# First norm, router and gates moved into the output projection and the experts' first slots

### Which function is being tuned?

```python
x = layernorm(x + attention(x))      # 32 heads, decayed linear attention; ends in gate * rmsnorm(attn) @ out_w.T
x = layernorm(x + experts(x))        # below
...                                  # state-space layer, then retrieval, each followed by a norm

def experts(flat):                   # 2048 tokens
    shared = sum over 2 of relu(flat @ w1 + b1) @ w2 + b2
    scores = sigmoid(flat @ centroids.T) + bias          # 16 routed experts
    vals, idx = top_k(scores, 4)
    gating = zeros.at[idx].set(vals); gating /= clip(gating.sum(-1), 1e-8)
    routed = sum over 16 of gating[:, e] * (relu(flat @ w1[e] + b1[e]) @ w2[e] + b2[e])
    return flat + shared + routed
```

### What was edited?

The norm phase and the router phase are gone. For token blocks 0 to 2 their work is done in the projection while the next token block is multiplied: `turn_x`, `score` and `turn_gates` on TensorE, `roots`, `copy_x`, `squash` and `store_gates` on ScalarE, `aggregate`, `normalize` and `choose` on VectorE, each after a fixed pair. For block 3 it is done in slots 2 to 10 of the experts' phase, with exponentials in place of the sigmoid and the root. The experts' weights are loaded in five chunks from the start of the experts' phase, and GpSimd cuts all 25 tiles there.

```diff
--- before.py
+++ after.py
...
-def layernorm_phase(nc, M, out=None, stats_ready=True):
...
+class Router:
+    def choose(self, then, now):
+        nc, score, kept, total, g = self.nc, self.score, self.kept, self.total, self.g
+        shape = [P, self.TPB, ROUTED]
+        then(nc.vector.tensor_tensor(score[:, :, :], score[:, :, :], self.bias[:, :].unsqueeze(1).broadcast_to(shape),
+                                     ALU.add))
+        now()
+        for t in range(self.TPB):
+            last = nc.vector.max(self.top[:, t, :], score[:, t, :])
+        then(last)
+        now()
+        then(nc.vector.tensor_tensor(kept[:, :, :], score[:, :, :],
+                                     self.top[:, :, TOP_K - 1:TOP_K].broadcast_to(shape), ALU.is_ge))
+        now()
+        then(nc.vector.tensor_tensor(kept[:, :, :], kept[:, :, :], score[:, :, :], ALU.mult))
+        now()
+        then(nc.vector.tensor_reduce(total[:, :], kept[:, :, :], AX.X, ALU.add))
+        now()
+        then(nc.vector.tensor_scalar(total[:, :], total[:, :], 1e-8, None, ALU.max))
+        now()
+        then(nc.vector.reciprocal(total[:, :], total[:, :]))
+        now()
+        return nc.vector.tensor_tensor(g[:, :, 0:ROUTED], kept[:, :, :], total[:, :].unsqueeze(2).broadcast_to(shape),
+                                       ALU.mult)
+    def product(self, to, M, i):
+        for t in range(self.TPB):
+            at = (i * self.TPB + t) * P
+            for c in range(KD):
+                last = self.nc.tensor.matmul(to[:, t * ROUTED:(t + 1) * ROUTED], M.xT[:, c, at:at + P],
+                                             self.cent[:, c, 0:ROUTED], start=(c == 0), stop=(c == KD - 1))
+        return last
...
 def projection_phase(nc, M, D, G, squares_sum):
...
-        woH = M.xL[:, :, :].rearrange("p k t -> p (k t)").rearrange("p (a d) -> p a d", a=PAIRS)
+        woH = s.sb("woH", [P, PAIRS, DM], FP32R)
...
+        x_bank = ps_sum[KD:2 * KD]
+        PE_FLIP, PE_TURN, PE_SCORE = 2, 8, 11
+        DVE_SCALE, DVE_ADD, DVE_NORM, DVE_CHOOSE = 2, 5, 9, 15
+        ACT_ROOT, ACT_COPY, ACT_SCORE, ACT_GATE = 8, 11, 14, 4
...
+                def turn_x(i):
+                    for t in range(BLK // P):
+                        if i and t % 2 == 0:
+                            pe.wait_ge(*((squashed, i) if t == 0 else (g_copied, i)))
+                        pe.wait_ge(normed, i * (BLK // P) + t + 1)
+                        for c in range(KD):
+                            last = nc.tensor.transpose(
+                                x_bank[t // 2][:, c * DM + (t % 2) * P:c * DM + (t % 2 + 1) * P],
+                                M.x[:, i * (BLK // P) + t, c * P:(c + 1) * P], M.ident[:, :])
+                        if t % 2:
+                            last.then_inc(x_turned, 1)
+                def score(i):
+                    pe.wait_ge(router_loaded, 32)
+                    pe.wait_ge(x_ready, i * 2 + 2)
+                    router.product(x_bank[0], M, i).then_inc(score_product, 1)
+                def turn_gates(i):
+                    pe.wait_ge(g_ready, i + 2)
+                    router.turn(x_bank[1], M).then_inc(g_turned, 1)
...
-                        if i and a == FLIP:
+                        if i >= 2 and a == PE_FLIP:
+                            turn_gates(i - 2)
+                        if i and a == PE_FLIP:
                             res.tensor(pe, i - 1, scaled, i * KD)
+                        if i and a == PE_TURN:
+                            turn_x(i - 1)
+                        if i and a == PE_SCORE:
+                            score(i - 1)
+                turn_gates(NBLK - 2)
...
+                def roots(i):
+                    act.wait_ge(aggregated, i + 1)
+                    nc.scalar.activation(rstd[:, :], mv[:, :, 1], ACT.Sqrt, bias=eps[:, 0:1]).then_inc(root, 1)
+                def copy_x(i, half):
+                    act.wait_ge(x_turned, i * 2 + half + 1)
+                    t = (i * (BLK // P) + 2 * half) * P
+                    nc.scalar.activation(M.xT[:, :, t:t + 2 * P], x_bank[half][:, :].rearrange("p (k t) -> p k t", k=KD),
+                                         ACT.Copy).then_inc(x_ready, 1)
+                def squash(i):
+                    act.wait_ge(score_product, i + 1)
+                    if i:
+                        act.wait_ge(g_ready, i + 1)
+                    nc.scalar.activation(router.score[:, :, :],
+                                         x_bank[0][:, 0:BLK // P * ROUTED].rearrange("p (t e) -> p t e", e=ROUTED),
+                                         ACT.Sigmoid).then_inc(squashed, 1)
+                def store_gates(i):
+                    act.wait_ge(g_turned, i + 1)
+                    nc.scalar.activation(router.of_block(M, i), x_bank[1][0:EXPERTS, :], ACT.Copy).then_inc(g_copied, 1)
+                    act.wait_ge(g_copied, i + 1)
+                    nc.scalar.dma_start(router.gates[:, i * BLK:(i + 1) * BLK], router.of_block(M, i)
+                                        ).then_inc(M.gates_stored, 16)
                 for i in range(NBLK):
                     for a in range(PAIRS):
                         reuse(act, i, a)
                         nc.scalar.activation(GH[(i * PAIRS + a) % NG][:, :], G[:, a, i * BLK:(i + 1) * BLK], ACT.Copy
                                              ).then_inc(G_high, 1)
+                        if i >= 2 and a == ACT_GATE:
+                            store_gates(i - 2)
+                        if i and a == ACT_ROOT:
+                            roots(i - 1)
+                        if i and a == ACT_COPY:
+                            copy_x(i - 1, 0)
+                            copy_x(i - 1, 1)
+                        if i and a == ACT_SCORE:
+                            squash(i - 1)
+                store_gates(NBLK - 2)
+                act.wait_ge(M.gates_stored, (NBLK - 1) * 16)
...
+                def aggregate(i):
+                    dve.wait_ge(res.stat, (i + 1) * (BLK // P))
+                    for t in range(BLK // P):
+                        last = nc.vector.bn_aggr(mv[:, t, :], M.stats[:, i * (BLK // P) + t, :])
+                    last.then_inc(aggregated, 1)
+                def normalize(i):
+                    dve.wait_ge(root, i + 1)
+                    then(nc.vector.reciprocal(rstd[:, :], rstd[:, :]))
+                    now()
+                    for t in range(BLK // P):
+                        x = M.x[:, i * (BLK // P) + t, :]
+                        nc.vector.tensor_scalar(x, x, mv[:, t, 0:1], rstd[:, t:t + 1], ALU.subtract, ALU.mult
+                                                ).then_inc(normed, 1)
+                def choose(i):
+                    dve.wait_ge(router_loaded, 32)
+                    dve.wait_ge(squashed, i + 1)
+                    if i:
+                        dve.wait_ge(g_turned, i)
+                    router.choose(then, now).then_inc(g_ready, 1)
...
+                            aggregate(i - 1)
+                        if i and a == DVE_NORM:
+                            normalize(i - 1)
+                        if i and a == DVE_CHOOSE:
+                            choose(i - 1)
...
-def router_phase(nc, M, gates, D, load_weights, cut_weights):
...
-STAGES = [("chain", 0), ("chain", 1), ("y", 0), ("chain", 2), ("y", 1), ("chain", 3), ("y", 2), ("y", 3)]
+STAGES = [("late", NBLK - 1), ("chain", 0), ("chain", 1), ("y", 0), ("chain", 2), ("y", 1), ("chain", 3), ("y", 2), ("y", 3)]
...
+LATE_USES = ("x0", "x1", "score", "gate")
+LATE_AT = {"stats": 2, "roots": 3, "normalize": 4, "x0": 5, "x1": 6, "score": 7, "choose": 8, "gate": 10}
+USES = {"late": LATE_USES, "chain": CHAIN_USES, "y": Y_USES}
+SPARE = {(i, use): n for n, (i, use) in enumerate((i, use) for stage, i in STAGES for use in USES[stage])}
...
-        router_phase(nc, M, gates, D, load_weights, lambda pool: cut_weights(pool, range(CUT_EARLY)))
...
+                load_weights(sp, 0)
+                sp.dma_start(b1[:, :], D["b1"]).then_inc(small_loaded, 16)
                 for k in range(BLEND_SLOTS):
                     if k < JOBS:
                         load_gate(k)
+                    if 1 <= k < LOADS:
+                        load_weights(sp, k)
+                    if k == LOADS - 1:
+                        load_steps()
...
+                def turn_x(half):
+                    pe.wait_ge(late, 2)
+                    spare_is_free(last, f"x{half}")
+                    for t in range(2):
+                        for c in range(KD):
+                            done = nc.tensor.transpose(spare[:, c * DM + t * P:c * DM + (t + 1) * P],
+                                                       M.x[:, last * 4 + 2 * half + t, c * P:(c + 1) * P], M.ident[:, :])
+                    done.then_inc(spare_full, 1)
+                def score():
+                    spare_is_free(last, "score")
+                    router.product(spare, M, last).then_inc(spare_full, 1)
```

(197 more changed lines are left out.)

102 lines of the change are left out of this document (10 added, 92 removed).

### What does the profiler show before the change?

How to read it: one execution, slowest core, us unless ns; L and a number is a source line. 1 busy time by engine, 2 the same in 40 slices (tenths; PEclk the granted TensorE clock), 3 DMA queues, 4 the chain that set the end, 5 groups by cost and what they waited for, 6 DMA issues and landing times.

```text
span 1810.2 us, 41894 instructions
## 1 busy us (share of the span) xinstructions
PE 1665.3 (92%) x16332; PEld 1307.7 (72%) x16332; DVE 1148.3 (63%) x2897; ACT 892.0 (49%) x1587; POOL 559.6 (31%) x468
## 2 busy tenths in 40 slices
PE   7999999999999899589999898777899999999998
PEld 6888888888888768368676666333577777787777
DVE  1023434443434467422388998899799899899994
ACT  4433333333233244255577676555666556566653
POOL 2233334333424350190087787754100000000000
PEclk9999999999999999889999999899999999999999
DMA  2001000001000020442354464652111211212120
GB/s 99 20 1 27 12 15 26 17 9 26 22 4 26 26 94 1 147 109 88 94 165 140 139 176 139 165 171 91 77 68 49 96 49 50 107 50 96 61 96 25
DMA packets 75795, 129.96 MB, mean 72 GB/s; under 512 B 13633, under 2 KB 41409, under 8 KB 73545
## 3 DMA queue, kind: packets, MB, share of 16 engines
q1 hardware_dynamic: 74540, 126.09, 22.2%
q10 hardware_dynamic: 1116, 1.98, 0.3%
HBM read 125.28 MB, written 2.77 MB: 71 GB/s over the span
## 4 chain that ended last, share of the span: by engine, by line
PE 34%; DVE 9%; issue 8%; ACT 3%; POOL 3%; DMA 0%; SPq 0%; ACTq 0%; DVEq 0%; POOLq 0%
PE mo_ps_out L2024 5%; PE mo_ps_wheel L1982 4%; PE mo_ps_wheel L2005 4%; PE mo_ps_a L1932 3%; PE mo_ps_wheel L1995 2%; PE mo_ps_a L2036 2%; DVE mo_ps_a L1537 1%; PE mo_ps_wheel L2015 1%; PE mo_ps_a L1939 1%; ACT re_sb_z L2169 1%; PE mo_ps_wheel L1165 1%; PE mo_ps_a L1952 1%; PE mo_ps_wheel L1167 1%; PE mo_ps_wheel L1166 1%; DVE mo_sb_hc L1549 1%
## 5 line engine op out<-in xcount | busy, mean ns | idle before, releaser
L545 POOL TENSOR_TENSOR g_sb_squares_sum<-g_sb_squares_sum,at_sb_qT 128x512 f32<-128x512 f32 x64 | 81.8, 1278 | 309.8 <-ACT at_sb_qT L476 309.8
L1325 POOL TENSOR_TENSOR mo_sb_bx<-mo_sb_dtx,mo_sb_bs 128x1024 f32<-128x1024 f32 x64 | 152.5, 2383 | 76.0 <-DVE mo_ps_a L1537 52.9
L2169 ACT ACTIVATE re_sb_z<-mo_ps_a 128x512 bf16<-128x512 f32 x192 | 107.4, 594 | 118.4 <-PE mo_ps_a L1932 75.5
L1529 DVE TENSOR_TENSOR mo_ps_wheel<-mo_ps_wheel,mo_sb_gate 128x512 f32<-128x512 f32 x100 | 69.5, 696 | 114.7 <-ACT mo_ps_wheel L1362 114.7
L507 DVE COPY at_sb_state<-at_ps_state_sum 128x128 f32<-128x128 f32 x64 | 18.5, 290 | 168.8 <-PE at_ps_state_sum L421 168.8
L1537 DVE TENSOR_TENSOR_SCAN mo_ps_a<-mo_ps_a,mo_sb_bx 128x512 f32<-128x512 f32 x104 | 123.1, 1217 | 2.4 <-ACT mo_ps_a L1443 1.4
L2024 PE MATMUL mo_ps_out<-re_sb_up,re_sb_W 128*128 128x256 f32 x512 | 121.1, 381 | 0.9 <-ACT re_sb_W L2154 0.9
L2024 PEld LDWEIGHTS mo_ps_out<-re_sb_up,re_sb_W 128*128 128x128 f32 x512 | 95.6, 190 | 18.1 <-issue 3.8
L516 DVE SCALAR_TENSOR_TENSOR g_sb_gated<-at_ps_out,at_sb_nw,g_sb_gated 128x512 f32 x64 | 48.1, 751 | 94.3 <-ACT at_sb_qT L476 94.3
L1375 ACT ACTIVATE mo_sb_gatedL<-mo_ps_wheel 128x512 fp32r<-128x512 f32 x100 | 59.9, 599 | 88.0 <-PE mo_ps_wheel L1174 87.4
L476 ACT ACTIVATE at_sb_qT<-at_ps_out 128x512 f32<-128x512 f32 x64 | 38.2, 597 | 127.4 <-PE at_ps_out L437 127.4
(11 more groups left out here) (296 smaller groups left out, 4724.6 us busy)
## 6 DMA issues: line engine op xcount, KB each, us to landing
re_sb_b_all<-re_b SPq DMA_DIRECT2D x16, 2048.0 KB, 7.8
mo_sb_bs<-mo_bc SPq DMA_DIRECT2D x64, 256.0 KB, 3.9
mo_sb_cs<-mo_bc SPq DMA_DIRECT2D x64, 256.0 KB, 3.7
mo_sb_gate<-mo_gates SPq DMA_DIRECT2D x36, 256.0 KB, 4.1
mo_sb_w<-in_w_dram SPq DMA_DIRECT2D x10, 640.0 KB, 9.1
at_sb_w<-in_qkv_w_dram SPq DMA_DIRECT2D x18, 256.0 KB, 3.1
mo_sb_gate<-mo_gates SPq DMA_DIRECT2D x20, 192.0 KB, 3.7
mo_sb_gate<-mo_gates SPq DMA_DIRECT2D x16, 224.0 KB, 3.4
```

Source lines behind the costliest of these rows:

```text
L545: nc.gpsimd.tensor_tensor(part, part, qT[n][:, :], ALU.add).then_inc(summed, 1)
L1325: nc.gpsimd.tensor_tensor(bx[l % 2][:, :, :], dtx[:, :, :], bs[l % NS][:, :].unsqueeze(1).broadcast_to([P, KD, BLK]), ALU.mult).then_inc(b ...
L2169: nc.scalar.activation(z[:, n, :, 4 * j:4 * j + 4, :], misc[j % 2][:, :].rearrange("p (r a t) -> p a r t", r=4, a=2), ACT.Copy).then_inc(S ...
```

### How long did it take before?

| what | value |
|---|---|
| median of 3 runs | 1816.73 us (1811.05 to 1818.26) |
| profiled execution | 1812.01 us, span 1810.2 us |
| PE busy | 1665.3 us (92%) |
| DVE busy | 1148.3 us (63%) |
| ACT busy | 892.0 us (49%) |
| POOL busy | 559.6 us (31%) |

### What was predicted before the run?

The prediction took TensorE to bound the projection, with VectorE nearly full. Saving 27 us, less 15 in the projection and 4.5 in the experts' slots, gave about 8 us gained: 1809 us, 1797 to 1822 in 8 of 10 cases.

### Did it help?

New time over old: 1.0113, so slower.

The changed kernel takes 1838.79 us (median of four runs, 1821.71 to 1840.44) against 1813.89 us before (median of four, 1810.76 to 1818.26): a ratio of 1.0113, 95% interval 1.0078 to 1.0148. It is slower by about 1%. Three of the four runs after lie at 1837.51 to 1840.44 us and one at 1821.71 us; the two medians alone would give 1.0137. The profiled execution took 1840.07 us with a span of 1838.1 us.

A forecast was written before the change was run, and what follows sets the result against it.

The forecast's parts named there:

- the turn to the next phase, the first load and the first cut: Between projection and first expert product: 6.1, 6.3 and 2.05 us stay of 41.4 us, about 14.5 us, so 27 us saved.
- The projection was to pay 15 us: In the projection, three blocks each cost about 3.2 us more TensorE work and 2 us of stall from VectorE.
- The last block's norm and router inside the experts' slots: In the experts' slots, where TensorE is full too, this late work costs another 4 to 5 us.
- Nothing later was to change: After the late work in the experts' slots, nothing changes and the rest moves up whole.
- The way to slower that the forecast named: VectorE/ScalarE chains and table loads starve TensorE 6 us more per block, likewise in slots: about 1824 us; slower by over 0.5%: 0.12.

### Why was the prediction wrong?

The forecast was 1809 us, a gain of about 8 us; the change made the kernel slower, 1838.79 against 1813.89 us.

The main cause: one instruction of VectorE was held by GpSimd for 32.94 us, and TensorE waited for it. The change moves the last block's normalization from a stretch in which GpSimd is idle into one in which GpSimd cuts weights without a break. That GpSimd is idle in the one and busy in the other could be read in the kernel before; its windows are:

```profile
...
740.00:750.00 10.00, 6.76 (x32) 4.80 (x32) 7.85 (x41) 5.78 (x13) 0.00 (x0) 0.69 0.00 2
...
780.00:800.00 20.00, 19.22 (x82) 15.14 (x81) 4.90 (x7) 11.18 (x20) 20.00 (x39) 0.99 0.67 129
...
```

At 740 to 750 us, where the norm phase stood, GpSimd's column is 0.00, and a normalization of 128x256 elements took 0.41 us. At 780 to 800 us, in the experts' first slots, it is 20.00 of 20. In the changed kernel the first normalization there took 32.94 us and ended 0.15 us after GpSimd's last cut, and TensorE stood still for 33 us. With GpSimd pausing for the late norm and the late choice, and nothing else altered, the four took 1.94 us together and the kernel 1801.26 us. With a gap of 0.07 us after each tile's cuts it took 1803.49 us in one run. So the hold costs 37.5 us, stall and restart together, and without it the change is worth 11.5 us (1801.26 against 1812.75 us before), near the 8 us forecast.

The Trainium skill, page "SBUF — State Buffer", section "Who interferes with whom", says that VectorE and GpSimd share one pair of memory ports, that an instruction of VectorE in a two-port mode or with two SBUF inputs contends for it, and that whoever issues first keeps it for its whole instruction. Both forms were held here: the four normalizations took 33.91 us with one tensor as source and 34.15 us with two. The form with one tensor falls under this rule only in a two-port mode, and no row shows that it ran in one. The trace disagrees on the length: by that rule the wait would end with one GpSimd instruction, 0.80 us at the most in the rows shown, and it lasted through 64 of them. Other waits of VectorE, in the kernel before and in the kernel with the gap, did end with one GpSimd instruction. Why these did and the long ones did not stays open.

Point by point:

- Of the stretch between projection and experts, the turn to the next phase, the first load and the first cut were to stay, 14.5 us. It was a little less: 12.9 us from the last product of the projection to the first expert product.
- The projection was to pay 15 us, 3.2 us of work and 2 us of stall in each of three blocks. Nearly right in sum: it ends 13.7 us later. The stall was sized too high: TensorE's waits for `GL` from 660 to 748 us come to 3.0 us, not 6. The other 10.7 us stand against 9.6 us of work, and a part of them may be the first 30 us of the projection, which ran at a granted clock of 0.85 against 0.95 before.
- The last block's norm and router inside the experts' slots were to cost 4 to 5 us. This is the step that failed. It gave TensorE being full as its only reason and had no term for a wait of VectorE on GpSimd. Between the gate multiplications of slots 3 and 11 the changed kernel goes from 14.7 us ahead of the kernel before to 24.4 us behind, 39.2 us. The late work itself was sized rightly: with GpSimd pausing the offset goes from 16.4 to 12.0 us ahead, 4.4 us.
- Nothing later was to change. Nearly: from slot 11 to slot 99 the kernel falls back by another 1.3 us with the hold and by 2.1 us with the pauses, and from there to the end of the span by another 2.3 and 1.0 us.
- The way to slower that the forecast named, chains and table loads that starve TensorE by 6 us more per block in the projection, did not occur. Its second half, the late chain stalling TensorE in the slots, did, with another cause and over five times the 6 us allowed for it. Its time of 1824 us is also added up wrongly: four times 6 us on top of 1809 us is 1833 us. That the result was slower, as this rival said, bears out nothing of its mechanism.

### What carries over to other kernels?

Before work is moved into a stretch, look at the busy column of every engine there, not only of the one that bounds it: a length that VectorE's instruction had beside an idle GpSimd need not hold beside a busy one. One instruction of a few hundred ns that suddenly spans many us, and ends when another engine falls idle, was held here, not busy. The cheap repair is on the holder's side: a wait of GpSimd on its own last instruction, once per tile, gave back 35 us in the one run here, where another form of the held instruction gave back nothing.

### What did the hardware show that was not expected?

A hold can last far longer than one instruction of the holder. It lasted 32.94 us over 64 GpSimd instructions in the changed kernel and 20.30 us in the kernel in which GpSimd paused for the late norm alone, where the first step of the choice was held; both ended with the stream of cuts.

It need not. In the router phase of the kernel before, GpSimd cut four tiles without a gap, and two instructions of VectorE with two SBUF sources came in between:

```profile
...
759.83 0.79 DVE L907 TENSOR_TENSOR ro_sb_kept<-ro_sb_score,ro_sb_top 128x256 f32<-128x256 f32 x1
760.29 0.91 POOL L1002 TENSOR_TENSOR mo_sb_w_part<-mo_sb_w,mo_sb_w2H 128x256 fp32r<-128x256 f32 x1
760.65 0.83 DVE L910 TENSOR_TENSOR ro_sb_kept<-ro_sb_kept,ro_sb_score 128x256 f32<-128x256 f32 x1
761.15 0.59 POOL L996 CAST mo_sb_w1H<-mo_sb_w 128x256 fp32r<-128x256 f32 x1
...
```

VectorE's two ended at 760.62 and 761.48 us, each 0.28 us behind the end of one cut, and the cuts behind them took 0.91 and 0.59 us instead of 0.73 and 0.40 us: the engines took turns. A little later in that kernel the same happened to two larger instructions with two SBUF sources. They took 3.13 us; in the changed kernel, with no cut beside them, 2.36 us.

```profile
...
773.74 3.13 DVE L1522 SCALAR_TENSOR_TENSOR all_sb_x_part<-all_sb_xT,mo_sb_xH 128x1024 fp32r<-128x1024 f32 x2 [10.69 <-ACT mo_sb_xH L1358]
...
```

```profile
...
774.09 1.70 POOL L999 TENSOR_TENSOR mo_sb_w_part<-mo_sb_w,mo_sb_w1H 128x256 fp32r<-128x256 f32 x1
775.75 1.71 POOL L1002 TENSOR_TENSOR mo_sb_w_part<-mo_sb_w,mo_sb_w2H 128x256 fp32r<-128x256 f32 x1
...
```

The two cuts took 1.70 and 1.71 us there instead of 0.73 us. So neither two SBUF sources nor a stream of cuts without a gap settles by itself whether VectorE waits for one cut or for all of them: both were present here, and also where the normalization with two sources was held for about 33 us. What decides it was not tried.

In these traces some instructions kept their lengths beside the cuts: the statistics of one SBUF tensor (four in 1.40 us at 769.54 us in the changed kernel), the multiplication in PSUM by a gate tile (0.70 us), and, in the kernel with a gap after each tile, the choice's reciprocal of 128x64 elements (0.55 us, as in the kernel in which GpSimd paused for norm and choice).
